# Expert layers: gathered rows that carry X, normed X and probability, the new X formed as y leaves PSUM, DRAM-to-DRAM output, steps written out

**Trace summary.** One profiled execution on the slowest core, in us unless ns is written; L12 is line 12 of the kernel. 1 busy time (PEld: TensorE's weight loads), 2 busy tenths in 40 slices (PEclk: granted clock), 3 DMA queues, 4 the chain that ended last, 5 costly groups with the idle time before them and its releaser, 6 DMA issues. The chain is left out here.

```text
span 671.1 us, 14328 instructions
## 1 busy us (share of the span) xinstructions
PE 546.2 (81%) x4881; PEld 297.6 (44%) x4882; DVE 468.1 (70%) x856; ACT 424.4 (63%) x764; POOL 125.3 (19%) x184
## 2 busy tenths in 40 slices
PE   3995499962634999999999899999999965389991
PEld 3895399961400122222222222222222245289991
DVE  4486544428778899999999789999996046724443
ACT  1135355521611699999989678899999945455550
POOL 1000267730010000000000000000003203046651
PEclk9998599995955699999999879999999995579997
DMA  6901111121661000001010010100000000212114
GB/s 185 325 0 41 36 44 47 47 57 39 200 210 61 1 13 27 16 12 37 14 37 15 3 37 13 38 13 10 30 3 1 2 1 0 64 32 48 47 43 138
DMA packets 32605, 33.35 MB, mean 50 GB/s; under 512 B 4006, under 2 KB 27366, under 8 KB 32550
## 3 DMA queue, kind: packets, MB, share of 16 engines
q1 hardware_dynamic: 29606, 26.57, 12.7%
q0 software_dynamic: 2944, 6.04, 3.5%
HBM read 19.89 MB, written 12.45 MB: 48 GB/s over the span
## 5 line engine op out<-in xcount | busy, mean ns | idle before, releaser
L1244 DVE TENSOR_REDUCE halves<-psum 128x2 f32<-128x1024 f32 x256 | 295.4, 1215 | 22.6 <-PE psum L1313 21.6
L1275 ACT ACTIVATE probs<-psum 128x512 f32<-128x512 f32 x512 | 274.5, 595 | 39.4 <-PE psum L1300 33.4
L1345 PE MATMUL psum<-probs,vst 128*32 128x256 f32 x2048 | 166.8, 398 | 7.4 <-ACT ctxT L1285 6.0
L1313 PE MATMUL psum<-kst,qst 48*128 48x512 bf16 x512 | 154.1, 412 | 22.4 <-DVE halves L1244 11.3
L1300 PE MATMUL psum<-qst,kst 51*128 51x512 bf16 x512 | 159.3, 391 | 5.5 <-issue 3.1
L775 PE MATMUL psum<-f_xT,f_w_now 128*128 128x128 f32 x736 | 93.5, 282 | 1.7 <-DVE f_xT L690 0.9
L775 PEld LDWEIGHTS psum<-f_xT,f_w_now 128*128 128x128 f32 x736 | 89.1, 198 | 3.1 <-DVE f_xT L690 1.5
L1345 PEld LDWEIGHTS psum<-probs,vst 128*32 128x32 f32 x2048 | 41.0, 108 | 109.7 <-issue 58.2
L1300 PEld LDWEIGHTS psum<-qst,kst 51*128 51x128 bf16 x512 | 34.0, 94 | 109.2 <-ACT probs L1275 89.1
L800 POOL DMA_INDIRECT f_xin<-h_rows,f_source x46 | 44.5, 968 | 124.8 <-DVE f_dest L660 94.5
L718 ACT ACTIVATE f_w_now<-w_sb 128x1024 f32 x46 | 48.4, 1056 | 30.6 <-PE psum L775 16.5
(11 more groups left out here) (186 smaller groups left out, 467.0 us busy)
## 6 DMA issues: line engine op xcount, KB each, us to landing
w_sb<-L_ffn_w SPq DMA_DIRECT2D x1, 4096.0 KB, 13.2
qst<-q_parts SPq DMA_DIRECT2D x64, 48.0 KB
kst<-k_parts SPq DMA_DIRECT2D x32, 96.0 KB
h_rows<-H SPq DMA_DIRECT2D x8, 256.0 KB, 2.3
work<-ys SPq DMA_DIRECT2D x8, 256.0 KB, 3.7
q_parts<-parts SPq DMA_DIRECT2D x4, 384.0 KB, 3.0
k_parts<-parts SPq DMA_DIRECT2D x4, 384.0 KB, 3.4
X<-L_attn_a_x SPq DMA_DIRECT2D x2, 512.0 KB, 4.5
```

The lines of the kernel that those rows point to most:

```text
L1244: dve.tensor_reduce(halves[:, s % 2, half, qt, 2 * pair:2 * pair + 2], bank, AX_X, ALU.max, negate=True).then_inc(dve_drained, 1)
L1275: act.activation(probs[:, a % 4, j, :], bank, ACT.Exp, scale=SCALE).then_inc(act_drained, 1)
L1313: last = pe.matmul(bank[:, j, :], qst[at:at + PROWS, s, pair, qt * P:(qt + 1) * P], kst[at:at + PROWS, b, pair, half * 512:(half + 1) * 51 ...
L1345: last = pe.matmul(VALUE_BANK[32 * h:32 * (h + 1), cols], vst[:, b, a, h, :], probs[:, a % 4, h, cols], start=(a + j == 0), stop=(a + j == ...
```

**Starting point.**

| what | value |
|---|---|
| median of 3 runs | 671.09 us (670.78 to 671.15) |
| profiled execution, its own time | 672.93 us |
| its span in the profile | 671.1 us |
| granted TensorE clock, mean | 0.894 |
| busy share PE / DVE / ACT / POOL | 81% / 70% / 63% / 19% |
| blocks of layer 1 | about 75 us to 146 us |
| blocks of layer 2 | about 586 us to 658 us |
| gather of a block, issue to landing (median) | 2.6 us |
| scatter of a block, issue to landing (median) | 2.3 us |
| store of a group of H, 256 KB (median) | 2.3 us |
| load of a group of y, 256 KB (median) | 3.7 us |
| store of a group of the output, 256 KB (median) | 2.5 us |
| load of 4,096 KB of weights | 13.2 us |
| instruction fetch | 55 packets, 0.76 MB in all |

**Task.**

```python
x = x + attn_a(layernorm(x), ...)
x = x + ffn(layernorm(x), router_w, router_b, w1, w2)
x = x + attn_b(layernorm(x), ...)
x = x + ffn(layernorm(x), router_w, router_b, w1, w2)

def ffn(hidden_states, router_w, router_b, w1, w2):     # 8 experts, DIM 128, FFN 512
    logits = x @ router_w + router_b
    route = softmax(logits, axis=1)
    max_prob, max_ind = max(route, axis=1), argmax(route, axis=1)
    for e in range(8):
        a, g = split(x @ w1[e], 2, axis=1)
        y = silu(a) * g @ w2[e]
        out = where((max_ind == e)[:, None], y, out)
    return out * max_prob
```

**Change tried.** A row in DRAM now has 257 numbers: X, the normed X and 1/sum(exp), which is the probability of the chosen expert; X is stored first, the rest after the norm and the Exp, which moves between the tiles of the norm. A gather brings such rows, with four instead of two ahead, each block into its own place in SBUF. VectorE forms the new X of a block in the operation that takes y out of PSUM, and that is what is scattered. Layer 1 then loads X and takes the statistics; layer 2 copies the scattered rows to the output from DRAM to DRAM. All 23 steps are written out on every engine.

```diff
         const_in = sem("const_in")
         w1_in, w2_in, bw_in = sem("w1_in"), sem("w2_in"), sem("bw_in")
-        h_stored = sem("h_stored")
+        rows_stored = sem("rows_stored")
         y_out = sem("y_out")
-        h_dram = dram("h_rows", [NT * P, P], F32)
-        ys_dram = dram("ys", [(NT + BLOCKS) * P, P], F32)
+        ROW = 2 * P + 1
+        rows_dram = dram("rows", [NT * P, ROW], F32)
+        xs_dram = dram("xs", [(NT + BLOCKS) * P, P], F32)
         qd = dram("q_parts", [len(PRODUCTS), BATCH * P, SEQ], BF16)
         kd = dram("k_parts", [len(PRODUCTS), BATCH * P, SEQ], BF16)
-        def steps(eng, count, body):
-            for n in range(4):
-                body(n, n % 2, n // 2)
-            with eng.Fori(2, count // 2 - 1) as i:
-                for k in range(2):
-                    body(i * 2 + k, k, i)
-            last_steps(count, body)
+        def steps(count, body):
+            for n in range(count + 2):
+                body(n, n % 2)
         def later_steps(eng, count, body):
...
             cmpb = sb("cmpb", [1, BLOCKS, EXPERTS])
             owner_f = sb("owner_f", [1, BLOCKS])
             owner = sb("owner", [1, BLOCKS], I32)
-            xin = sb("xin", [P, 2, P])
+            hrow = sb("hrow", [P, NT, P + 1])
+            xin = sb("xin", [P, BLOCKS, ROW])
             dest = sb("dest", [P, BLOCKS], I32)
             xT = sb("xT", [P, 2, P])
             up = sb("up", [P, 2, FFN])
             gated = sb("gated", [P, 2, FFN])
             w1_now = sb("w1_now", [P, 2, 2 * FFN])
-            yout = sb("yout", [P, BLOCKS, P])
             h_ready = sem(f"{tag}_h")
             e_in, e_done, oh_ready, r_done = (sem(f"{tag}_{n}") for n in ("ei", "e", "oh", "r"))
             tokens_ready, places_ready, found = (sem(f"{tag}_{n}") for n in ("tok", "pla", "found"))
-            xin_ready = [sem(f"{tag}_xin{s}") for s in range(2)]
+            AHEAD = 4
+            xin_ready = [sem(f"{tag}_xin{s}") for s in range(AHEAD)]
+            prob_ready = sem(f"{tag}_prob")
             shiftn_ready = sem(f"{tag}_shiftn")
             dest_ready = sem(f"{tag}_dest")
-            y_in = [sem(f"{tag}_y_in{g}") for g in range(NT // 4)]
+            x_in = [sem(f"{tag}_x_in{g}") for g in range(NT // 4)]
             xt_done, xT_ready, a_done, g_done, up_ready, gated_ready, w1_ready, y_done, y_ready = (
                 sem(f"{tag}_{n}") for n in ("xt", "xT", "a", "g", "upr", "gat", "w1r", "y", "yr"))
             owner_ready = sem(f"{tag}_owner")
...
                     link(dve.tensor_tensor(onehot[:], revb, slot_f[:].unsqueeze(2).broadcast_to([P, NT, EXPERTS]),
                                            ALU.is_equal))
                     dve.tensor_copy(onehot_bf[:], onehot[:]).then_inc(oh_ready, 1)
+                    dve.wait_ge(e_done, 1)
+                    link(dve.tensor_reduce(prob[:], below[:], AX_X, ALU.add))
+                    dve.reciprocal(hrow[:, :, P], prob[:]).then_inc(prob_ready, 1)
                     dve.wait_ge(r_done, 1)
                     link(dve.tensor_reduce(cnt[:], banks[4][:, 0:NT * EXPERTS].rearrange("p (t e) -> p e t", t=NT),
                                            AX_X, ALU.add))
...
                     link(dve.tensor_reduce(owner_f[:], cmpb[:], AX_X, ALU.add))
                     dve.tensor_scalar(owner[:], owner_f[:], -1.0, None, ALU.add).then_inc(owner_ready, 1)
-                    dve.wait_ge(e_done, 1)
-                    link(dve.tensor_reduce(prob[:], below[:], AX_X, ALU.add))
-                    link(dve.reciprocal(prob[:], prob[:]))
-                    def step(n, s, stored):
+                    def step(n, s):
                         if inside(n + 1):
                             dve.wait_ge(xt_done, n + 2)
...
                                               ).then_inc(gated_ready, 1)
                         if inside(n - 1):
                             dve.wait_ge(y_done, n)
-                            dve.tensor_copy(tile_of(yout, n - 1), Y_BANKS[1 - s][:, 0:P]).then_inc(y_ready, 1)
+                            row = xin[:, n - 1, 0:P]
+                            dve.scalar_tensor_tensor(row, Y_BANKS[1 - s][:, 0:P], xin[:, n - 1, 2 * P:ROW], row,
+                                                     ALU.mult, ALU.add).then_inc(y_ready, 1)
                     dve.wait_ge(xt_done, 1)
                     dve.tensor_copy(xT[:, 0, :], banks[5][:, 0:P]).then_inc(xT_ready, 1)
-                    steps(dve, BLOCKS, step)
-                    for g in range(NT // 4):
-                        dve.wait_ge(y_in[g], 16)
-                        for t in range(4 * g, 4 * g + 4):
-                            dve.scalar_tensor_tensor(X[:, t, :], work[:, t, :], prob[:, t:t + 1], X[:, t, :],
-                                                     ALU.mult, ALU.add).then_inc(x_done, 1)
-                        if layer == 0:
-                            dve.wait_ge(x_done, 4 * (g + 1))
+                    steps(BLOCKS, step)
+                    if layer == 0:
+                        for g in range(NT // 4):
+                            dve.wait_ge(x_in[g], 16)
                             for t in range(4 * g, 4 * g + 4):
                                 dve.bn_stats(stats[:, t, :], X[:, t, :])
...
                     act.wait_ge(shiftn_ready, 1)
                     for t in range(NT):
-                        act.activation(H[:, t, :], X[:, t, :], ACT.Identity, bias=shiftn[:, t:t + 1],
+                        if t == 4:
+                            act.wait_ge(e_in, 1)
+                            act.activation(below[:], below[:], ACT.Exp).then_inc(e_done, 1)
+                        act.activation(hrow[:, t, 0:P], X[:, t, :], ACT.Identity, bias=shiftn[:, t:t + 1],
                                        scale=rstd[:, t:t + 1]).then_inc(h_ready, 1)
-                    act.wait_ge(e_in, 1)
-                    act.activation(below[:], below[:], ACT.Exp).then_inc(e_done, 1)
                     def fetch(n, s):
                         e = act.value_load(owner[0:1, bass.ds(n, 1)], min_val=0, max_val=EXPERTS - 1)
...
                         act.activation(w1_now[:, s, :], w1_sb[:, bass.ds(e, 1), :].rearrange("p a n -> p (a n)"),
                                        ACT.Copy).then_inc(w1_ready, 1)
-                    def step(n, s, stored):
+                    def step(n, s):
                         if inside(n + 1):
                             fetch(n + 1, 1 - s)
                         if inside(n):
...
                     act.wait_ge(w1_in, 16)
                     act.wait_ge(owner_ready, 1)
                     fetch(0, 0)
-                    steps(act, BLOCKS, step)
+                    steps(BLOCKS, step)
                 @block.tensor
                 def _(pe):
...
                     def expert_of(n):
                         return pe.value_load(owner[0:1, bass.ds(n, 1)], min_val=0, max_val=EXPERTS - 1)
-                    def enter(s, use):
-                        pe.wait_ge(xin_ready[s], use * 16)
-                        pe.transpose(banks[5][:, 0:P], xin[:, s, :], ident).then_inc(xt_done, 1)
-                    def step(n, s, stored):
+                    def enter(n):
+                        pe.wait_ge(xin_ready[n % AHEAD], (n // AHEAD + 1) * 16)
+                        pe.transpose(banks[5][:, 0:P], xin[:, n, P:2 * P], ident).then_inc(xt_done, 1)
+                    def step(n, s):
                         if inside(n):
                             pe.wait_ge(xT_ready, n + 1)
                             pe.wait_ge(w1_ready, n + 1)
...
                                                      w1_now[:, s, at:at + P], xT[:, s, :], start=True, stop=True)
                                 last.then_inc(done, 1)
                         if inside(n + 1):
-                            enter(1 - s, stored + 1 + s)
+                            enter(n + 1)
                         if inside(n - 1):
                             e = expert_of(n - 1)
                             pe.wait_ge(gated_ready, n)
...
                                                  start=(j == 0), stop=(j == FJ - 1))
                             last.then_inc(y_done, 1)
-                    enter(0, 1)
-                    steps(pe, BLOCKS, step)
+                    enter(0)
+                    steps(BLOCKS, step)
                 @block.gpsimd
                 def _(pool):
                     def fetch(n):
-                        pool.indirect_dma_start(xin[:, n % 2, :], None, h_dram,
+                        pool.indirect_dma_start(xin[:, n, :], None, rows_dram,
                                                 bass.IndirectOffsetOnAxis(source[:, n:n + 1], 0)
-                                                ).then_inc(xin_ready[n % 2], 16)
-                    pool.wait_ge(h_stored, 16 * (NT // 4) * (layer + 1))
+                                                ).then_inc(xin_ready[n % AHEAD], 16)
```

(38 more changed lines are left out.)

**Forecast.** TensorE was taken to bound the blocks inside both expert layers, with serial work ending them. Savings of 3.6 + 4.1 + 1.0 - 0.4 = 8.3 us gave a forecast of 662.8 us, range 658.5 to 668.

**After the run.** Change in run time: -0.82%.

The changed kernel takes 666.01 us (median of 5 runs, 664.48 to 667.65), the kernel before 671.15 us beside it; the ratio is 0.9918, 95% interval 0.9893 to 0.9942. A second comparison, on more runs, gave 665.1 against 671.82 us, ratio 0.9906 (0.9882 to 0.9931). So the change makes the kernel 5 to 7 us faster, which is under 1% of its time, where 8.3 us were forecast. The profiled execution of the changed kernel took 666.01 us with a span of 664.2 us; the one of before was a long one of its kind (672.93 us where the median is 671.1), so the two traces stand 6.9 us apart, more than the 5.1 us of the first two medians.

A forecast was written before the change was run, and what follows sets the result against it.

The forecast's parts named there:

- Layer 1's end: End of layer 1: without multiply-adds VectorE waits for the loads and ends near 155.5 instead of 159.1; 3.6 us saved.
- Layer 2's end: End of layer 2: four direct transfers end the span near 667 instead of 671.1 us; 4.1 us saved.
- The fear that such a transfer is spread over few engines: Output at layer 2's end: a DRAM-to-DRAM transfer takes 10 us instead of 4; slower kernel overall 0.05.
- The steps inside, "covered by TensorE": Inside both expert layers: a step starts every 2.79 us; wider gathers and the fused operation stay beside the matmuls.
- The first gather: Start of each layer: only this gather is exposed, and wider rows lengthen it by 0.2 us, 0.4 us in all.
- The loop: Step loop of both layers: writing the steps out saves the loop's return, about 0.5 us a layer, 1.0 us.
- The feared starving by code written out: The 32 formerly looped steps: TensorE lacks instructions, 3.32 instead of 2.79 us each, 17 us added; slower kernel overall 0.05.

**Why the prediction was right in its direction and too large in its size.**

**The main cause.** The kernel is 5 to 7 us faster (ratios 0.9918 and 0.9906) because two serial stretches that nothing covered became shorter. The new X is formed while it leaves PSUM, inside the steps, and nothing has to be done to it afterwards. In layer 1 the stretch from the first load to the next norm took 10.85 to 11.05 us in three traces with the old end and 7.0 to 7.2 us in two of the changed kernel; with only the 16 multiply-adds put back, the stretch was 10.72 us and the time rose by 4.2 us, 3.5 of them in this stretch. In layer 2 the stretch from the first transfer to the end fell from between 9.6 and 10.4 us in the same three traces to 6.27 us; with the result taken through SBUF again, without arithmetic, it was 9.31 us and the time rose by 3.0 us. So in layer 1 the arithmetic paid, and in layer 2 mainly the second pass of transfers.

**Layer 1's end, forecast at 3.6 us.** The forecast was that without 1.12 us of multiply-add in each of four groups VectorE would wait for the loads and end 0.87 us behind the last one. It does: in the first trace of the changed kernel the last load lands near 154.8 us and the statistics end at 155.7, in the second near 154.5 and at 155.4. The margin is small: the 16 statistics take 3.8 and 3.7 us from the first one on, of which only 0.6 and 0.5 us are pauses. The gain is 3.84 us in the first pair of traces, one of each kernel. This step held.

**Layer 2's end, forecast at 4.1 us.** The last DRAM-to-DRAM transfer was assumed to take 4 us as the loads do; it took 4.0 us (3.5 in the median of the four). The first pair of traces gives 10.41 - 6.27 = 4.14 us. But two more traces with the old end had a shorter one, 9.62 and 9.86 us, so the mean gain is nearer 3.7 us: the forecast took for the kernel one execution in which VectorE waited for a load of y. The fear that such a transfer is spread over few engines and takes 10 us did not come true.

**The steps inside, "covered by TensorE".** This held. The pitch of a step is 2.79 us before and after although VectorE's operation out of PSUM went from 0.29 to 0.35 us and a gather's rows from 512 to 1,028 bytes.

**The first gather, forecast 0.2 us longer a layer.** From its issue to the first transpose it took 2.75, 2.76 and 3.12 us in layer 1 and 2.67 to 2.74 us in layer 2 in the three traces with the old rows, and 3.07 to 3.15 and 2.94 to 2.95 us in the two of the changed kernel. That is 0.5 us in all, where 0.4 were forecast. The other thing that moved before the gather, the Exp between the tiles of the norm, cost nothing: from the norm's first operation to the gather it is 18.9 us before and 18.8 to 18.9 us after, in both layers.

**The loop, forecast at 1.0 us: the step that failed.** One pitch of 3.32 us at the loop's first return in one layer of one trace was taken for a fixed cost of the return, in both layers. In the kernel before with its steps written out and nothing else changed the time was 672.81 us against 671.82 (ratio 1.0013, 1.0000 to 1.0027): nothing came back. In layer 1 the same loop has no such pitch, and in a second trace of the unchanged kernel the loss was 0.2 us. Why the return costs 0.8 us in one layer and nothing in another stays open. The feared starving by code written out did not come true either: from the third step on every pitch there is 2.79 us.

Summed over all of these traces, the gain is 3.8 + 3.7 - 0.5 = 7.0 us, and without the loop's 1.0 the forecast would have been 7.3 us. The longer comparison measured 671.82 - 665.1 = 6.7 us. The first gave 5.1 us, with an interval of the ratio that reaches to 0.9893, which is 7.2 us. What is left is scatter of the executions (the kernel before ran from 670.0 to 673.0 us in 22 of them). Part of it is visible: the granted clock rises from 0.50 to 1.00 (1.2 to 2.4 GHz) while TensorE is at the first two steps of a layer, and how far it has got then differs. The 16 w1 matmuls of the second step in layer 1 took 2.05 us in one trace of the changed kernel and 2.66 in the other. Also the untouched stretch from the norm behind layer 1 to layer 2's norm took from 407.9 to 410.0 us in the eight traces. The trace with 410.0, that of the multiply-adds put back, was 2.9 us behind the changed kernel's some 75 us into the stretch, and its granted clock from 230 to 235 us was 0.61 where the kernel before had 1.00. That the first comparison fell to 5.1 us by this alone is likely but not shown.

**What to carry to other kernels.**

Arithmetic between the last transfers of a stage and the next stage is paid for as far as those transfers do not cover it: 3.5 us for the 16 multiply-adds of layer 1, which keep VectorE busy for 4.5 us. The same arithmetic in the operation that empties PSUM made it 0.06 us a block longer beside a busy TensorE, and the pitch did not move. So move what depends only on the row into the row that is gathered. Data that only has to change its place in DRAM needs no stop in SBUF; leaving the stop out was worth 3 us here. A single odd pitch in one trace is not a cost: look for it at the same place in the other layer, and the length of a stretch in a second trace, before either enters a sum.

**What the hardware showed that was not expected.**

A store whose rows lie 1,028 bytes apart was slow here: 258 KB in pieces of 516 bytes landed in 5.7 us (5.2 in the second trace), and 256 KB of X in pieces of 512 bytes at the same distance in 5.0 us; the kernel before stored 256 KB in dense rows of 512 bytes in 2.3 us. In the changed kernel with rows of 1,280 bytes, each starting at a multiple of 256, 384 KB landed in 2.8 us and X in 3.6 us. That run changed the start of the rows and the length of the pieces together, so which of the two counts is not told apart; for X alone the pieces stayed at 512 bytes, and it fell from 5.0 to 3.6 us by the distance of the rows, or because the stores queued behind it were done sooner. The Trainium skill, "DMA: Bandwidth & Descriptors", "How a descriptor splits into AXI transactions", says of a descriptor that does not start at a multiple of 256 bytes that its first transaction begins at the boundary below, and that the bytes before the start are fetched unused and still cost beats of the transfer. In these stores the rows that start off a multiple are written, not fetched; they agree in direction at most, and the gather, which fetches such rows and did not gain (2.8 to 3.0 us with a quarter more bytes), gives no sign of it.

At the end of the kernel two transfers of each group, 3.7 us of load and 2.5 us of store, became one of 3.5 us for the same 256 KB. Much of such a time does not go by the bytes: the four 64 KB loads of the softmax attention's weights took 2.0 to 2.6 us in the trace of the kernel before, where stores of 256 KB took 2.3 and 2.5 us. The Trainium skill, same page, section "Anatomy of one DMA — SWDGE (gpsimd) path", is about DMAs that GpSimd issues and puts most of a fixed cost of about 2 us on the confirmation that the last byte has landed. The transfers here are issued by SyncE; no run separates the confirmation from the rest, but none of these transfers at the end took under 2.3 us.
